# Last mixture of experts: the layer-normalized input of a chunk made on ScalarE as x/sigma + shift, instead of two GpSimd passes

### What does this kernel compute?

```python
# L, E, H, F, K = 4, 4, 128, 512, 2
def _moe_layer(x, rw, rb, g, b, w1, b1, w2, b2):
    logits = jnp.einsum('bsh,he->bse', x, rw) + rb
    probs = jax.nn.softmax(logits, axis=-1)
    vals, idx = jax.lax.top_k(probs, K)
    vals = vals / vals.sum(axis=-1, keepdims=True)
    mu = x.mean(axis=-1, keepdims=True)
    xc = x - mu
    xhat = xc * jax.lax.rsqrt((xc * xc).mean(axis=-1, keepdims=True) + EPS)
    xe = xhat[None] * g[:, None, None, :] + b[:, None, None, :]
    h = jax.nn.gelu(jnp.einsum('ebsh,ehf->ebsf', xe, w1) + b1[:, None, None, :], approximate=False)
    y = jnp.einsum('ebsf,efh->ebsh', h, w2) + b2[:, None, None, :]
    expert_out = x[None] + y
    comb = jnp.einsum('bsk,bske->bse', vals, jax.nn.one_hot(idx, E, dtype=x.dtype))
    return jnp.einsum('bse,ebsh->bsh', comb, expert_out)
x = hidden_states
for l in range(L):
    x = _moe_layer(x, router_w[l], router_b[l], ln_g[l], ln_b[l], w1[l], b1[l], w2[l], b2[l])
```

### Which lines change?

POOL still makes 1/sigma (`rstd`). DVE then makes `shift` = -mean/sigma by one small instruction at e = 1, and ACT makes `z` = x * rstd + shift by four Identity activations of 128 x 128, between the Gelus of the third and the fourth quarter at e = 1. The two POOL passes over 128 x 512 are gone. For the first chunk the three run ahead of everything else.

```diff
--- before.py
+++ after.py
@@ -1134,6 +1134,7 @@
         mv = sb("mv", [P, CB, 2])
         veps = sb("veps", [P, CB])
         rstd = sb("rstd", [P, CB])
+        shift = sb("shift", [P, CB])
         z = sb("z", [P, CB, P])
         if post:
             gb = sb("gb", [P, 2, P])
@@ -1157,6 +1158,7 @@
         b1_ready = sem("b1_ready")
         stats_ready = sem("stats_ready")
         rstd_ready = sem("rstd_ready")
+        shift_ready = sem("shift_ready")
         xh_ready = sem("xh_ready")
         x_transposed = sem("x_transposed")
         xT_ready = sem("xT_ready")
@@ -1277,19 +1279,10 @@
             def rstds(n):
                 pool.wait_ge(stats_ready, n + 1)
                 link(tt(veps[:, :], mv[:, :, 1], env.eps[:, 0:1].to_broadcast([P, CB]), ALU.add))
-                ins = tt(rstd[:, :], veps[:, :], env.minus_half[:, 0:1].to_broadcast([P, CB]), ALU.pow)
-                if post:
-                    ins.then_inc(rstd_ready, 1)
-                else:
-                    link(ins)
-
-            def normalize(n):
-
-                rstds(n)
-                after(pool, xh_transposed, n)
-                link(tt(z[:, :, :], H[:, mine(n), :], mv[:, :, 0:1].to_broadcast([P, CB, P]), ALU.subtract))
-                tt(z[:, :, :], z[:, :, :], rstd[:, :].unsqueeze(2).to_broadcast([P, CB, P]),
-                   ALU.mult).then_inc(xh_ready, 1)
+                if not post:
+                    after(pool, xh_ready, n)
+                tt(rstd[:, :], veps[:, :], env.minus_half[:, 0:1].to_broadcast([P, CB]),
+                   ALU.pow).then_inc(rstd_ready, 1)
 
             def route_weigh(n):
                 pool.wait_ge(tanh_ready, n + 1)
@@ -1342,7 +1335,7 @@
                     residual(k)
 
             if not post:
-                normalize(0)
+                rstds(0)
             pool.wait_ge(c_in, 16 * n_c)
             route_weigh(0)
             if not post:
@@ -1355,7 +1348,7 @@
                     if g > 1 and (g - 2) % E > 0:
                         add_expert(g - 2)
                     if e == 0 and not post and head(n):
-                        normalize(n)
+                        rstds(n)
                     if e == AT["weigh"] and head(n):
                         route_weigh(n)
                     if prepares(k) and e >= 2:
@@ -1381,6 +1374,15 @@
                 after(act, r_full, FT * E * (n - 1))
                 nc.scalar.activation(xe[:, n % 2, HI, :], bank[:, :], ACT.Copy).then_inc(xhi_ready, 1)
 
+            def normalize(n):
+
+                act.wait_ge(shift_ready, n + 1)
+                after(act, xh_transposed, n)
+                for j in range(CB):
+                    mm = nc.scalar.activation(z[:, j, :], H[:, CB * (n % NCH) + j, :], ACT.Identity, bias=shift[:, j:j + 1],
+                                              scale=rstd[:, j:j + 1])
+                mm.then_inc(xh_ready, 1)
+
             def head_xh(n):
                 act.wait_ge(xh_transposed, n + 1)
                 high_part(n, psZ)
@@ -1399,6 +1401,8 @@
                 after(act, expert_done, g - 1)
                 nc.scalar.activation(hp[:, g % 2, HI, f, :], psR[:, f, :], GELU, bias=bias).then_inc(h_ready, 1)
 
+            if not post:
+                normalize(0)
             head_x(0)
             if not post:
                 head_xh(0)
@@ -1424,6 +1428,8 @@
                     if e == AT["xT"] and head(n):
                         head_x(n)
                     gelus(g, 2)
+                    if e == 1 and head(n) and not post:
+                        normalize(n)
                     gelus(g, 3)
 
         @block.vector
@@ -1461,6 +1467,12 @@
                 for j in range(CB):
                     mm = nc.vector.bn_aggr(mv[:, j, :], st[:, j, :])
                 mm.then_inc(stats_ready, 1)
+
+            def head_shift(n):
+                dve.wait_ge(rstd_ready, n + 1)
+                after(dve, xh_ready, n)
+                nc.vector.scalar_tensor_tensor(shift[:, :], mv[:, :, 0], -1.0, rstd[:, :], ALU.mult,
+                                               ALU.mult).then_inc(shift_ready, 1)
 
             def head_low(n):
 
@@ -1543,6 +1555,7 @@
 
             if not post:
                 head_stats(0)
+                head_shift(0)
             dve.wait_ge(c_in, 16 * n_c)
             split_weights(0)
             if not post:
@@ -1564,6 +1577,8 @@
                     if e == 2 and k > 0:
                         finish(k - 1)
                     hidden_low(g, 0)
+                    if e == 1 and head(n) and not post:
+                        head_shift(n)
                     if e == 2 and head(n) and post:
                         head_low(n)
                     if e == AT["pick"] and head(n):
```

### Where does the old version spend its time?

One profiled execution on the slowest core, in us unless ns is written; L12 is line 12 of the kernel. 1 busy time (PEld: TensorE's weight loads), 2 busy tenths in 40 slices (PEclk: granted clock), 3 DMA queues, 4 the chain that ended last, 5 costly groups with the idle time before them and its releaser, 6 DMA issues. The chain is left out here.

```text
span 2101.6 us, 42115 instructions
## 1 busy us (share of the span) xinstructions
PE 1851.8 (88%) x14640; PEld 1336.2 (64%) x14640; DVE 1524.6 (73%) x3891; ACT 1262.1 (60%) x2364; POOL 1027.0 (49%) x1230
## 2 busy tenths in 40 slices
PE   6999999699889189917878969999999999999998
PEld 3555555366555178704555647877778877787776
DVE  4999888377776357626777849778877777787775
ACT  2666666144434078703444527778877887888886
POOL 4676443245656500047666515554565456544443
PEclk9999999699999599956888979999999999999999
DMA  4344110000000077510000011211221122111121
GB/s 131 132 138 143 65 68 18 22 2 7 17 12 22 30 248 244 191 49 23 23 22 21 6 43 61 61 41 41 61 61 41 41 61 61 41 41 41 54 57 52
DMA packets 82593, 131.22 MB, mean 62 GB/s; under 512 B 13392, under 2 KB 39376, under 8 KB 79440
## 3 DMA queue, kind: packets, MB, share of 16 engines
q1 hardware_dynamic: 78288, 120.13, 18.2%
q0 software_dynamic: 4096, 8.40, 1.4%
HBM read 88.91 MB, written 39.62 MB: 61 GB/s over the span
## 5 line engine op out<-in xcount | busy, mean ns | idle before, releaser
L1504 DVE TENSOR_TENSOR m_hp<-m_h,m_hp 128x512 fp32r<-128x512 f32 x512 | 413.8, 820 | 168.0 <-ACT m_hp L1400 165.3
L1398 ACT ACTIVATE m_h<-m_psR,m_b1f 128x512 f32<-128x512 f32 x512 | 355.1, 693 | 166.1 <-PE m_psR L1643 127.5
L1400 ACT ACTIVATE m_hp<-m_psR,m_b1f 128x512 fp32r<-128x512 f32 x512 | 351.8, 687 | 0.0
L551 ACT ACTIVATE xa_E<-xa_psB 120x512 f32<-120x512 f32 x384 | 208.5, 595 | 159.6 <-PE xa_psB L926 159.6
L1309 POOL TENSOR_TENSOR m_yT<-m_yT,m_yg 128x512 f32<-128x512 f32 x96 | 145.3, 1514 | 262.6 <-DVE m_yg L1517 262.6
L630 DVE TENSOR_REDUCE xa_M<-xa_psA 128x4 f32<-128x480 f32 x384 | 233.2, 647 | 51.8 <-PE xa_psA L887 49.8
L887 PE MATMUL xa_psA<-xa_Kbd,xa_QK 32*128 32x480 f32 x768 | 241.3, 670 | 12.1 <-DVE xa_M L630 6.1
L917 PE MATMUL xa_psB<-xa_Qbd,xa_QK 32*120 32x512 f32 x768 | 234.1, 674 | 0.1
L1641 PE MATMUL m_psR<-m_xe,m_ws 128*128 128x512 f32 x512 | 213.4, 417 | 0.0
L1643 PE MATMUL m_psR<-m_xe,m_ws 128*128 128x512 f32 x512 | 204.1, 399 | 0.0
L1642 PE MATMUL m_psR<-m_xe,m_ws 128*128 128x512 f32 x512 | 202.9, 396 | 0.0
(11 more groups left out here) (275 smaller groups left out, 4396.4 us busy)
## 6 DMA issues: line engine op xcount, KB each, us to landing
m_gs<-m_gd SPq DMA_DIRECT2D x128, 256.0 KB, 3.5
m_ws<-parts SPq DMA_DIRECT2D x23, 1028.0 KB, 6.1
rows<-xa_blank SPq DMA_DIRECT2D x71, 256.0 KB, 3.6
parts<-xa_parts SPq DMA_DIRECT2D x16, 512.0 KB, 2.9
m_raw<-in_m_w SPq DMA_DIRECT2D x32, 256.0 KB, 4.2
m_xin<-rows SPq DMA_DIRECT2D x23, 256.0 KB, 2.8
rows<-m_yr SPq DMA_DIRECT2D x23, 256.0 KB, 2.4
xa_raw<-in_m_w SPq DMA_DIRECT2D x16, 256.0 KB, 3.7
```

Of the source, the lines that this page charges most:

```text
L551: nc.scalar.activation(E[0:S, 2 * (rnd % 2) + a, :], psB[0:S, a, :], ACT.Exp).then_inc(e_ready, 1)
L1398: nc.scalar.activation(h32[:, f, :], psR[:, f, :], GELU, bias=bias)
L1400: nc.scalar.activation(hp[:, g % 2, HI, f, :], psR[:, f, :], GELU, bias=bias).then_inc(h_ready, 1)
L1504: nc.vector.tensor_tensor(hp[:, g % 2, LO, f, :], h32[:, f, :], hp[:, g % 2, HI, f, :], ALU.subtract).then_inc(hlo_ready, 1)
```

### How long did it take before?

| | before |
|---|---|
| median time of 3 runs | 2108.19 us (2107.57 to 2111.01) |
| time of the profiled execution | 2103.32 us |
| its span in the profile | 2101.6 us |
| granted TensorE clock, mean of the span | 0.928 |
| PE busy | 1851.8 us, 88% |
| DVE busy | 1524.6 us, 76% of 1900 to 2000 us |
| ACT busy | 1262.1 us, 82% of 1900 to 2000 us |
| POOL busy | 1027.0 us, 45% of 1900 to 2000 us |
| `m_z` made by POOL, L1290 and L1291 | x32 each, 1245 to 2051 us about |

### Faster or slower?

Change in run time: +0.71%.

| | before | after |
|---|---|---|
| median | 2109.6 us (4 runs, 2107.57 to 2111.85) | 2124.76 us (4 runs, 2121.1 to 2128.2) |
| ratio after / before | | 1.0071, 95% interval 1.0046 to 1.0097 |
| time of the profiled execution | 2103.32 us | 2127.8 us |
| from the first transpose of the last mixture to its last transpose of routing weights | 826.2 us | 845.4 us |

The kernel became slower by about 15 us (medians).

A forecast was written before the change was run, and what follows sets the result against it. The prediction took the last mixture to be bound by PE, stopped regularly only by the wait for routing weights. Its terms, +5, -5 and about -1 us, summed to about -1 us; forecast 2107 us, range 2099 to 2115.

The forecast's parts named there:

- +5 us for 20 chunks without weight splitting: Last mixture, chunks where POOL splits no weights: the routing chain starts about 0.25 us later in each, +5 us.
- -5 us for 12 weight-splitting chunks: POOL's splitting starts 2.4 us earlier, sparing DVE's low part at e = 2: -0.7, less about 0.3, -0.4 us each.
- -1 us for the start: Start of the first chunk: the change saves about 1 us.
- PE's wait for the routing weights: One wait per chunk in the last mixture still stops PE regularly: 17.2 us in 30 chunks, weights finished by POOL at e = 3.
- the block takes about 1.0 us: ACT's four 128 x 128 activations: 0.6 to 1.2, likely 1.0 us, estimated from a 128 x 512 copy of 0.60 us.
- a delay of 0.25 us per plain chunk: DVE gets the Gelu later, has 0.70 us slack before the low part starting the routing chain; chain about 0.25 us later.
- ACT's idle 1.39 us: Behind the Gelu that follows the four activations, ACT idles 1.39 us for PE, which absorbs them on ACT.
- the last layer is like the plain chunks: Last layer: no term of its own; chunks without weight splitting were all given about 0.25 us later chain start.
- The strongest way to the other side: Four activations cost 1.2 us or more, DVE can't catch up: 0.5 us in each of 32 chunks, 2123 us; slower 0.20.

### Why was the prediction wrong?

The main cause of the loss: the four new activations (the block) hold ACT for 1.54 us in front of a Gelu. DVE has to turn that Gelu's result into its low part before it can choose the experts of the next chunk, and it had only about 0.78 us to spare there. So the routing weights come later, and PE stops for them at the end of each chunk: 1.03 us instead of 0.40 in plain chunks (POOL splits no weights in them), 2.03 instead of 0.82 in the last layer. The block without any other part of the change, added to the kernel before, cost 22.6 us (2130.34 against 2107.78 us), about 7 of them in the first six chunks, where TensorE ran in part at a lower granted clock (0.79). The whole change with the block placed behind that Gelu took 2103.96 us, 3.8 us less than before.

The prediction took 2107 us from three terms: +5 us for 20 chunks without weight splitting, -5 us for 12 weight-splitting chunks, -1 us for the start. The two profiled executions show +7.6 us in 12 plain chunks, +7.3 in six of the last layer, +0.2 in eight weight-splitting ones, and +2.4 in the first five chunks. Another 1.6 us is lower clock behind one stop of the last layer.

- That PE's wait for the routing weights is what a delay or a gain reaches: right. It went from 17.2 to 31.8 us in 30 chunks. The growth of the stops by kind of chunk sums to 15.1 us in the profiled executions, whose stage grew by 19.2 us. That it meets the 15.2 us between the medians so closely is partly luck.
- That the block takes about 1.0 us, out of 0.6 to 1.2: this term was mis-sized, and it is the main step that failed. It takes 1.54 us. The estimate started from one copy of 512 columns, 0.60 us, and allowed too little for issuing four instructions and for their two operands from a tile. The kernel's own rows bore on this: an Identity activation of 128 x 128 with a bias from a tile already took 0.36 us in the attention, where a copy of that size took 0.28. With scale and bias from tiles and input from SBUF one takes 0.51 us here, as the row of the tile in the kernel after shows (durations in ns: least, median, most):

```profile
L1382 ACT ACTIVATE m_z<-H,m_shift,m_rstd x128: 477/509/521, 1248.1 to 2076.4; 128x128 f32<-128x128 f32 x128
```

  The Trainium skill, page "ScalarE: Activation LUTs", section "What ACT_TABLE_LOAD costs", gives 186 ns and 0.833 ns per column for an activation, 93 ns more for each pointer operand, and an overlap of 93 ns of successive ones. For two pointers and 128 columns that is an estimate of 479 ns, and of 4 x (479 - 93) ns = 1.54 us from the start of four to the start of what follows. The trace nearly agrees on the single one, 509 ns in the median, and agrees on the four, 1.54 us from the block's start to the next Gelu.
- That the 0.70 us of slack of DVE leaves a delay of 0.25 us per plain chunk: the way of reckoning was right, and its result fell with the block's size. Measured from the routing transposes of the chunk before, DVE's low part behind the block came 1.52 us later, and the next low part, which starts the choice, followed it 0.78 us more closely (1.86 us behind it instead of 2.64). So the routing chain starts 1.52 - 0.78 = 0.74 us later. 0.63 us of it reached PE, in 12 chunks; POOL's sum and weights at the end of the chain took 3.80 us instead of 3.91.
- That ACT's idle 1.39 us absorbs the block: only ACT was absorbed by it. This idle time lay behind the Gelu that DVE needed, and the block stood ahead of it. With the block behind the Gelu the idle time really took it: PE's stop in plain chunks was 0.40 us as before.
- That weight-splitting chunks (in which POOL also splits weights of the next layer) gain 0.4 us each: in layers 2 and 3 they neither gained nor lost (1.00 to 1.03 us). The mechanism was right: the low part that had overlapped POOL's splitting fell from 1.40 to 0.68 us. But the routing chain began about 0.75 us later, where the prediction had 0.3, and both cancel. With POOL's passes gone and no block these chunks saved 0.30 us, less than the 0.7 us of that one instruction, as the earlier splitting slowed other low parts.
- That the last layer is like the plain chunks: wrong, and this was missing from the sum. There POOL adds the residual while DVE works on the choice. Before, this pass overlapped one low part of DVE (1.22 us instead of 0.69). With the chain later it no longer delayed that low part but one 128 x 16 instruction of the choice, 0.87 instead of 0.17 us, and POOL's last instruction for the weights took 0.54 instead of 0.22 us. PE's stop grew by 1.21 us, 0.58 more than in plain chunks, in six chunks: 3.5 us. With the residual moved behind the routing weights the last layer's stop was 1.02 us, and the kernel took 2116.5 us instead of 2124.76.
- That the start saves 1 us: wrong by the trace. PE's first wait for the normalized rows fell only from 3.86 to 3.50 us, and the first chunk took 4.4 us more, as DVE and ACT, which need 1/sigma now, stood still until POOL had made it.
- The strongest way to the other side was named, 0.5 us in each of 32 chunks and 2123 us, with the right mechanism; it was held unlikely because the block was thought small. That its time came near the measured one is partly luck, as the chunks grew by 0.03, 0.63 and 1.21 us and not by 0.5 each.

### What carries over to other kernels?

When work moves to an engine with spare time, its place in that engine's order matters more than the engine's busy share: ask whose result it stands in front of, and how much slack the consumer of that result has, not the engine that does the work. Here, with the same work taken off POOL, one place cost 15 us and the next one, a single pair of Gelus later, gained 4 us. Small instructions are priced from rows of their own shape and operands, never as a fraction of a large one. And when a chain moves in time, look at what it now runs beside: the same later start cost 0.63 us where nothing new ran beside it, almost nothing where it came with the end of a collision, and 1.21 us where it met a new one.

### What did the runs show of the hardware?

A pass of POOL can hold up a small instruction of DVE until the pass ends. While POOL added the residual in the last layer of the kernel after (1997.85 us, 1.68 us long), DVE's reduction with one input took its usual 0.17 us, while the next instruction, with two inputs from SBUF, took 0.87 us and ended with POOL's pass; with that pass elsewhere it took 0.17 us. The Trainium skill, page "SBUF — State Buffer", section "Who interferes with whom", says that a DVE instruction with two SBUF inputs contends with a GpSimd instruction that reads SBUF, and one with at most one such input does not, outside certain modes. The trace agrees with both halves.

Two stops of PE of similar length can be followed by different clocks. Behind one of the six stops of the last layer in the kernel after, PE ran at its lower level, 1.2 GHz: successive matmuls start 0.43 us apart instead of 0.23 (timeline of PE), and the mean granted clock of the 8 us around it is 0.79 (windows: us, busy times, PEclk, DMA share, GB/s). That chunk took 28.46 us, the other four measured from start to start 26.88 to 26.89 us. In the kernel before with the block alone added, the first five of the same six stops, of 2.03 and 2.04 us, were followed by full clock (1.00 from 1954 to 2092 us) and the sixth by 0.86 (2092 to 2104 us), while in its first layer stops of 2.15 and 2.34 us were followed by 0.79 and one of 2.43 us by 1.00. What made this stop different is not settled; no run tested it.

```profile
2009.41 0.63 PE L1657 MATMUL m_psR<-m_xe,m_ws 128*128 128x512 f32 x1
2009.83 0.63 PE L1658 MATMUL m_psR<-m_xe,m_ws 128*128 128x512 f32 x1
...
2011.97 0.40 PE L1657 MATMUL m_psR<-m_xe,m_ws 128*128 128x512 f32 x1
```

```profile
1987.00:2008.00 21.00, 19.48 (x95) 15.79 (x93) 16.88 (x38) 18.48 (x33) 8.06 (x10) 1.00 0.20 64
2008.00:2016.00 8.00, 7.66 (x29) 6.05 (x30) 4.17 (x15) 4.38 (x7) 1.65 (x3) 0.79 0.05 10
```
